# Row maxima in PSUM, GpSimd work split by graph, a DMA transpose, and two banks per PSUM read

**Profiler page.** How to read it: one execution, slowest core, us unless ns; L and a number is a source line. 1 busy time by engine, 2 the same in 40 slices (tenths; PEclk the granted TensorE clock), 3 DMA queues, 4 the chain that set the end, 5 groups by cost and what they waited for, 6 DMA issues and landing times.

```text
span 560.7 us, 10624 instructions
## 1 busy us (share of the span) xinstructions
PE 505.3 (90%) x3571; PEld 313.3 (56%) x3571; DVE 501.4 (89%) x1149; ACT 356.4 (64%) x888; POOL 274.6 (49%) x285
## 2 busy tenths in 40 slices
PE   7469999999999999999999999999999998998573
PEld 4245656565656565665656565656656565665341
DVE  3437789999999999999999999999999999997875
ACT  4224675858586775758585867757585858676542
POOL 0121465564646474654646464745546454653424
PEclk9869999999999999999999999999999999998876
DMA  8300202040311204040403012030403031100013
GB/s 267 104 1 1 77 2 75 2 133 1 91 41 34 101 1 131 0 131 0 131 0 100 30 27 104 0 131 0 131 0 131 0 91 41 58 1 0 0 58 113
DMA packets 27933, 32.80 MB, mean 58 GB/s; under 512 B 1401, under 2 KB 27906, under 8 KB 27906
## 3 DMA queue, kind: packets, MB, share of 16 engines
q1 hardware_dynamic: 27888, 32.46, 18.4%
q10 hardware_dynamic: 18, 0.00, 0.0%
HBM read 19.88 MB, written 12.58 MB: 58 GB/s over the span
## 4 chain that ended last, share of the span: by engine, by line
PE 40%; DVE 39%; issue 6%; POOL 2%; ACT 2%; DVEq 0%; POOLq 0%
PE ps L459 32%; DVE attmax L1103 6%; DVE x L1055 6%; DVE xq L1133 5%; DVE st L1060 5%; PE ps L465 4%; DVE mx L1099 3%; DVE w_in L1127 2%; PE ps L525 2%; DVE xt_lo L1073 2%; DVE masked L1093 2%; DVE masked L1094 2%; DVE st L931 1%; PE ps L541 1%; DVE mv L1184 1%
## 5 line engine op out<-in xcount | busy, mean ns | idle before, releaser
L459 PE MATMUL ps<-yw_hi,xt_hi 128*128 128x384 f16 (+1 forms) x384 | 125.6, 327 | 12.1 <-DVE y_lo L1043 12.1
L459 PE MATMUL ps<-yw_hi,xt_lo 128*128 128x384 f16 (+1 forms) x384 | 124.9, 325 | 0.0
L459 PE MATMUL ps<-yw_lo,xt_hi 128*128 128x384 f16 (+1 forms) x384 | 124.9, 325 | 0.0
L757 ACT ACTIVATE y_hi<-ps 128x384 f16<-128x384 f32 (+1 forms) x128 | 56.8, 480 | 76.6 <-PE ps L459 76.5
L762 ACT ACTIVATE ex<-masked,ebias,k_att 128x128 f32<-128x128 f32 x192 | 92.1, 484 | 7.7 <-DVE ebias L1106 7.7
L1346 POOL TENSOR_SCALAR ve<-mv 128x4 f32<-128x4 f32 (+1 forms) x33 | 14.1, 428 | 116.3 <-DVE mv L1184 80.3
L1043 DVE TENSOR_TENSOR y_lo<-ps,y_hi 128x384 f16<-128x384 f32 (+1 forms) x128 | 68.0, 545 | 1.9 <-ACT y_hi L757 1.7
L459 PEld LDWEIGHTS ps<-yw_hi,xt_hi 128*128 128x128 f16 x384 | 37.2, 97 | 44.5 <-DVE y_lo L1043 22.5
L1381 POOL TENSOR_TENSOR w_in<-x,brow 128x1536 f32<-128x1536 f32 (+1 forms) x17 | 55.6, 3274 | 0.0
L1410 POOL TENSOR_TENSOR xb<-x_t,b 128x1536 f32<-128x1536 f32 x16 | 55.1, 3441 | 0.0
L459 PE MATMUL ps<-xt_lo,a_hi 128*128 128x512 f16 x144 | 54.6, 379 | 0.0
(11 more groups left out here) (139 smaller groups left out, 1274.1 us busy)
## 6 DMA issues: line engine op xcount, KB each, us to landing
x_t<-x SPq DMA_DIRECT2D x16, 768.0 KB, 5.0
out<-w_in SPq DMA_DIRECT2D x15, 768.0 KB, 6.5
adj_t<-adj SPq DMA_DIRECT2D x16, 256.0 KB, 5.3
w_in<-L_gnn_W SPq DMA_DIRECT2D x6, 192.0 KB, 3.4
w_in<-L_gnn_W SPq DMA_DIRECT2D x2, 576.0 KB, 9.5
out<-w_in SPq DMA_DIRECT2D x4, 192.0 KB, 3.2
brow<-L_gnn_b SPq DMA_DIRECT2D x2, 192.0 KB, 7.3
brow<-L_ffn_bias SPq DMA_DIRECT2D x1, 192.0 KB, 7.6
```

The costliest lines, as they stand in the source:

```text
L459: mm = pe.matmul(acc, st, mv, start=(opens and n == 0), stop=(closes and n == len(pairs) - 1))
L757: nc.scalar.activation(y_hi[:, half, i, lo:hi], ring_w[n % 4][:, 0:hi - lo], ACT.Copy).then_inc(y_hi_done[n], 1)
```

**Timings so far.**

- Time, median of 3 runs: 561.84 us (558.96 to 562.14)
- Profiled execution, its time: 562.51 us
- Profiled execution, its span: 560.7 us
- Busy: PE: 505.3 us (90% of the span), 3571 instructions
- Busy: DVE: 501.4 us (89%), 1149 instructions
- Busy: ACT: 356.4 us (64%), 888 instructions
- Busy: POOL: 274.6 us (49%), 285 instructions
- Chain that ended last: PE 40%, DVE 39%, issue 6%, POOL 2%, ACT 2%
- Granted TensorE clock, mean: 0.966 of full speed
- DMA: 32.80 MB, mean 58 GB/s

**Reference program.**

```python
x = x + gnn(layernorm(x), adj, adj, W1, b1, W2, b2, W3, b3, W4, b4)
x = x + ffn(layernorm(x), weight_t, bias)

def gnn(x, sec, sen, ...):
    q, k = x @ W1.T + b1, x @ W2.T + b2
    att = q @ k.T / 28.0
    dia_att = softmax(where(sec == 0, NEG, att))
    prior_att = softmax(where(sec == 0, NEG, 2.0 * sec + 4.0 * sen))
    fusion_att = softmax(where(sec == 0, NEG, dia_att * prior_att))
    g_x1 = (fusion_att @ x) @ W3.T + b3
    no_self_att = softmax(where(sec == 1, NEG, att))
    g_x2 = (no_self_att @ g_x1) @ W4.T + b4
    return g_x1 + g_x2

def ffn(x, weight_t, bias):
    x_int8 = clip(round(x / 0.02), -128, 127)
    return (x_int8 @ weight_t) * (0.02 * 0.01) + bias
```

**Patch.** The change has four parts.

- The row maxima of the masked scores (`mx`) and the maxima made from them (`attmax`) lie in the PSUM bank of the scores and no longer in SBUF. The semaphore `scores_read` is now raised when the last of them has been read.
- POOL's instructions over four graphs (bias for the final sum, product of exponentials, bias for x1) become one instruction for each graph.
- The quantised rows are transposed from SBUF to SBUF by a DMA that SP issues. PE's twelve transposes and ACT's two copies from PSUM go away. SP issues the transpose first in a step, then the store, then the loads.
- ACT's and DVE's reads of the Y products, of the attention output and of the quantised layer's output take two banks by one instruction, and the two masked scores are made by one instruction. A semaphore is raised for each pair of products, so PE writes a pair again only when the whole pair has been read. The order of the work on ACT and DVE within a step changes with it.

```diff
         gt_bank = [ps[:, i, :] for i in (2, 1)]
         xt_bank = [ps[:, i, :] for i in (0, 1, 2)]
         s_bank = ps[:, 3, :]
+        mx = s_bank[:, 0:2 * G].rearrange("p (k g) -> p k g", k=2)
+        attmax = s_bank[:, 2 * G:4 * G].rearrange("p (k g) -> p k g", k=2)
 
 
...
             load(first, 0, 1)
             sp.dma_start(wq_in[:], Wq.rearrange("(c p) m -> p c m", p=P)).then_inc(wq_loaded, 16)
 
+            def quantised_t(t, count, graphs):
+
+                lo, hi = graphs
+                sp.wait_ge(ident_ready, 1)
+                sp.wait_ge(xq_done, count)
+                sp.wait_ge(z_ps[1], t - 2)
+                sp.dma_start_transpose(xqt[:, lo:hi].rearrange("p g c m -> p (g c) m"),
+                                       xq[:, lo:hi].rearrange("p g d -> p (g d)")).then_inc(xqt_loaded, 16)
+
             def step(t, half, b, c):
+                if c:
+                    quantised_t(t, t - 1, (0, G))
+                    g = t.value - 2
+                    for h in range(2):
+                        sp.wait_ge(out_done[h], t - 1)
+                    dst = out_dram[g] if isinstance(g, int) else \
+                        out_dram[bass.ds(g, 1)].rearrange("k n g d -> (k n) g d")
+                    sp.dma_start(dst, o_t[:, half]).then_inc(stored[half], 16)
                 if not (t.peeled and t.value + 2 >= NG):
 
 
                     sp.wait_ge(keep_done, t + 1)
                     sp.wait_ge(masked_done, t + 1)
                     load(t, half, 2)
-                if c:
-                    g = t.value - 2
-                    for i in range(G):
-                        sp.wait_ge(out_done[i], t - 1)
-                    dst = out_dram[g] if isinstance(g, int) else \
-                        out_dram[bass.ds(g, 1)].rearrange("k n g d -> (k n) g d")
-                    sp.dma_start(dst, o_t[:, half]).then_inc(stored[half], 16)
+
+            def store_group(g):
+                for h in range(2):
+                    sp.wait_ge(out_done[h], g + 1)
+                sp.dma_start(out_dram[g], o_t[:, g % 2]).then_inc(stored[g % 2], 16)
 
             def finish():
-                for g in (NG - 3, NG - 2):
-                    for i in range(G):
-                        sp.wait_ge(out_done[i], g + 1)
-                    sp.dma_start(out_dram[g], o_t[:, g % 2]).then_inc(stored[g % 2], 16)
+                t, t1, t2 = last(sp)
+                quantised_t(t, t - 1, (0, G))
+                store_group(NG - 3)
+                quantised_t(t1, t1 - 1, (0, G))
+                quantised_t(t2, t2 - 1, (0, 2))
+                sp.wait_ge(xqt_loaded, landed(t2, -1))
+                quantised_t(t2, t2 + 0, (2, G))
+                store_group(NG - 2)
                 for i in range(G):
-                    sp.wait_ge(out_done[i], NG)
+                    sp.wait_ge(out_last[i], 1)
                     sp.dma_start(out_dram[NG - 1, :, i], o_t[:, 1, i]).then_inc(stored[1], 16)
                 sp.wait_ge(stored[0], 16 * (NG // 2))
                 sp.wait_ge(stored[1], 16 * (NG // 2 + G - 1))
...
 
             def y_unit(half, n):
                 i, second = divmod(n, 2)
-                lo, hi = (D, D + Y2) if second else (0, D)
-                cols, rows = slice(lo, hi), slice(P * i, P * (i + 1))
+                cols, rows = slice(W * second, W * second + D + 1), slice(P * i, P * (i + 1))
                 pairs = []
                 for k in range(C):
                     pairs += [(xt_hi[:, half, k, rows], yw_hi[:, k, cols]),
                               (xt_hi[:, half, k, rows], yw_lo[:, k, cols]),
                               (xt_lo[:, half, k, rows], yw_hi[:, k, cols])]
-                product(ring_w[n % 4][:, 0:hi - lo], pairs).then_inc(y_ps[n], 1)
+                mm = product(ring_w[n % 4][:, 0:D + 1], pairs)
+                if second:
+                    mm.then_inc(y_ps[i], 1)
 
             def q_unit(half, j):
...
                 product(q_bank[j], pairs).then_inc(q_ps[j], 1)
 
             def z_unit(i):
-                product(ring_w[i][:, 0:D], [(xqt[:, i, k, :], wq[:, k, :]) for k in range(C)]
-                        ).then_inc(z_ps[i], 1)
+                mm = product(ring_w[i][:, 0:D], [(xqt[:, i, k, :], wq[:, k, :]) for k in range(C)])
+                if i % 2:
+                    mm.then_inc(z_ps[i // 2], 1)
...
 
             def o_unit(half, i):
                 f_pairs, pf_pairs = o_pairs(half, i)
-                product(ring_w[i][:, 0:D], f_pairs + pf_pairs).then_inc(o_ps[i], 1)
+                mm = product(ring_w[i][:, 0:D], f_pairs + pf_pairs)
+                if i % 2:
+                    mm.then_inc(o_ps[i // 2], 1)
 
             def transposes_x(t, b):
...
                     pe.wait_ge(xt_lo_done[k], t + 1)
                 for n in range(4):
                     if b and c:
-                        pe.wait_ge(x1_done[n], t - 1)
+                        pe.wait_ge(x1_done[n // 2], t - 1)
                     elif b:
-                        pe.wait_ge(y_lo_done[4 + n], t + 0)
+                        pe.wait_ge(y_lo_done[2 + n // 2], t + 0)
                     if first and n == 1:
                         pe.wait_ge(v_ready, 1)
                     if first and n == 2:
                         pe.wait_ge(prep_sb, 3 + 4 * C)
                     y_unit(half, n)
-                for n in (4, 5):
-                    pe.wait_ge(y_lo_done[n - 4], t + 1)
-                    y_unit(half, n)
-                if c:
-                    pe.wait_ge(xq_done, t - 1)
-                    quantised_t(0)
-                    quantised_t(1)
-                for n in (6, 7):
-                    pe.wait_ge(y_lo_done[n - 4], t + 1)
-                    y_unit(half, n)
+                for i in (2, 3):
+                    pe.wait_ge(y_lo_done[i - 2], t + 1)
+                    y_unit(half, 2 * i)
+                    y_unit(half, 2 * i + 1)
                 if first:
                     pe.wait_ge(a_ready, 1)
                 q_unit(half, 0)
 
             def z_units(t, units):
 
+                pe.wait_ge(xqt_loaded, landed(t, -1))
                 for n in units:
-                    pe.wait_ge(xqt_done[n // 2], t - 1)
-                    pe.wait_ge(y_lo_done[4 + n], t + 1)
+                    pe.wait_ge(y_lo_done[2 + n // 2], t + 1)
                     z_unit(n)
 
             def o_units(t, half, c):
 
                 pe.wait_ge(ft_done, t + 0)
                 pe.wait_ge(gt_lo_done, t + 0)
-                pe.wait_ge(y_lo_done[2 * G - 1], t + 0)
+                pe.wait_ge(y_lo_done[G - 1], t + 0)
                 for n in range(G):
                     if c:
-                        pe.wait_ge(out_done[n], t - 1)
+                        pe.wait_ge(out_done[n // 2], t - 1)
                     else:
-                        pe.wait_ge(y_lo_done[4 + n], t + 1)
+                        pe.wait_ge(y_lo_done[2 + n // 2], t + 1)
                     o_unit(half, n)
 
...
                 nc.scalar.activation(bound[:, 1], keep1[:], ACT.Identity, bias=neg_s[:],
                                      scale=KEEP).then_inc(bound_done, 1)
 
-            def y_high(t, half, n):
-                i, second = divmod(n, 2)
-                lo, hi = (D, D + Y2) if second else (0, D)
-                act.wait_ge(y_ps[n], t + 1)
-                nc.scalar.activation(y_hi[:, half, i, lo:hi], ring_w[n % 4][:, 0:hi - lo],
-                                     ACT.Copy).then_inc(y_hi_done[n], 1)
+            def y_high(t, half, i):
+                act.wait_ge(y_ps[i], t + 1)
+                nc.scalar.activation(y_hi[:, half, i].rearrange("p (h w) -> p h w", h=2)[:, :, 0:D + 1],
+                                     ring_2[i % 2][:, :, 0:D + 1], ACT.Copy).then_inc(y_hi_done[i], 1)
 
             def exps(t, kind):
...
                 if closes:
                     ins.then_inc(v2_done, 1)
 
-            def quantised_sb(t):
-                act.wait_ge(z_ps[G - 1], t - 2)
-                for h in range(2):
-                    act.wait_ge(xqt_ps[h], t - 1)
-                    nc.scalar.activation(
-                        xqt[:, 2 * h:2 * h + 2].rearrange("p g c m -> p (g c m)"),
-                        u_bank[h][:, 0:2 * D], ACT.Copy).then_inc(xqt_done[h], 1)
-
             def f_high(t):
                 act.wait_ge(fn_done, t + 0)
...
 
             def to_q0(t, half, b, c):
 
-                act.wait_ge(o_ps[G - 1], t - 1)
-                y_high(t, half, 0)
+                act.wait_ge(o_ps[1], t - 1)
                 if c:
 
                     act.wait_ge(nm2_done, t - 1)
                     act.wait_ge(xq_done, t - 2)
                     norm50(half, range(G))
+                y_high(t, half, 0)
+                if b:
+                    exps_att(t, DIA)
                 y_high(t, half, 1)
+                if b:
+                    exps_att(t, NOSELF)
                 y_high(t, half, 2)
                 if b:
-                    exps_att(t, DIA)
```

(174 more changed lines are left out.)

96 lines of the change are left out of this document (36 added, 60 removed).

**Effect.** The kernel now needs 0.66% more time.

The changed kernel took 564.95 us (median of 6 runs, 562.69 to 565.98) against 561.4 us before (6 runs, 558.96 to 562.14). The ratio is 1.0066, with a 95% interval of 1.0038 to 1.0093: slower by a little, and clear of noise. The profiled execution has a span of 562.3 us.

The account below looks back on a forecast made before the run. The prediction took the loop, about 30.4 us a step, to close through both PE and DVE, nearly always busy. It summed 562 - 7 (loop) + 2 (end) to about 557 us, and predicted 556 us, range 537 to 578 us.

Parts of the forecast that it names:

- gain of 0.5 us a step: Middle of the loop: 1.8 us of PE's losses removed against 1.3 us of waits returning; about 7 us over 14 steps.
- The first term: PE in the loop: waits of 0.68 and 0.31 us and transposes of 0.84 us go away, 1.8 us a step together.
- The 1.3 us: PE's new waits per step for whole Y pairs: the fifth product needs a long ACT copy and DVE subtraction after the normalisation.
- The other side: Second pair's subtraction late on DVE behind rounding and sums: pairs hold PE 1.5 us longer a step than estimated, about 575 us.
- attmax: DVE in the loop: 2.25 us falls to about 0.2 us with PSUM operand and POOL split, freeing about 2 us a step.
- GpSimd's split: POOL's split in the loop: with the PSUM operand, expected to bring attmax from 2.25 to about 0.2 us.
- The end of the kernel: Nothing hides the DMA transpose there, some 5 us against PE's 0.84 us and an ACT copy; 2 to 3 us returns.

**Why the prediction was wrong.**

**The main cause.** The change frees PE and DVE, and the new reading of the Y products takes it all back: with Y copied and subtracted bank by bank in the old order, and all the rest of the change kept, the kernel took 535.6 us instead of 565 us. So this one part costs 29 us, and the rest of the change is worth 26 us (561.4 - 535.6). In twelve steps of the changed kernel PE stands waiting for 29.0 us, 27.0 of them for the low parts of Y; in the run with the old reading its list of waits is empty.

**What in that part costs.** It is where the reads stand, more than their width. A pair is complete only when PE has made its second product, and the changed order sets the first copy behind the normalisation of the quantised rows on ACT (2.5 us), the first subtraction behind the clipping, and the second behind the rounding and the sums on DVE. PE then waits 1.68 and 0.56 us for banks. With one bank at a time at these same places the kernel took 565.8 us, no better than with pairs: PE waited less for the low parts of Y and more among the transposes of x. With the first copy moved ahead of the normalisation, the second ahead of the exponentials, and DVE's subtractions with them, it took 553.1 us, with pairs and with single banks alike. The rest of the old order is worth another 17.5 us with single banks (535.6 us); which of its moves brings them was not separated. With the old order and single banks, but PE waiting for both of a pair, it took 543.8 us: the joint release costs 8 us there. The pairs are thus not innocent. The old order has the normalisation between the two copies of the first pair, filling ACT's wait for GpSimd with the first one. A two-bank read cannot stand on both sides of it, and in the changed kernel the pair is complete, at 281.62 us, only as the normalisation begins, at 281.70.

**The step that failed.** The prediction set 1.8 us a step that PE loses in waits and transposes before, and that go away, against 1.3 us of new waits for the pairs, and so reckoned with a gain of 0.5 us a step. The first term was right: 14.1 us of waits and 8.2 us of transposes left PE in twelve steps, 1.86 us a step. (The transposes hold PE for 0.68 us and not 0.84, as the next product's start shows, but a further wait of 0.16 us went too.) The 1.3 us failed. Measured, PE's waits are 29.0/12 = 2.4 us a step, and each step became 0.57 us longer (31.47 against 30.90 us). The mechanism was right for the larger part: the fifth product's wait for a copy and a subtraction behind the normalisation. But that wait alone is 1.7 us a step in the mean, and 0.56 us for the second pair and 0.17 us among the transposes of x, which the 1.3 us did not count, come on top.

**The other side.** The prediction's strongest case against itself was that the second pair's subtraction comes late behind the rounding and the sums, 1.5 us a step, 575 us. That wait is real, but it is the smaller one, 0.56 us. The larger stands at the first pair, behind the normalisation.

**What was right.** attmax, an operation on eight numbers a row, was expected to fall from 2.25 to about 0.2 us, and took 0.23 us. Putting the maxima back in SBUF made the changed kernel 6.7 us slower (571.7 us). That is less than 2 us a step: DVE stood idle for 41 us in twelve steps of the changed kernel (377.6 - 336.2) against 8 us before, so it seems that most of what attmax freed became idle time. And the attmax wait was DVE's wait for GpSimd's add, as assumed. The operand in PSUM was enough to end it: with the maxima in PSUM but GpSimd's adds whole again, attmax took 0.23 us in the midst of an add of 3.45 us, where the kernel before, with its maxima in SBUF, needed 2.69 us in median. In the same run with whole adds the prior's mask, of two SBUF inputs, ran 3.88 us and ended half a microsecond behind an add of 3.43 us that had begun just before it. The Trainium skill, "SBUF — State Buffer", section "SBUF: two separate sides", says that a DVE operation with two SBUF inputs and a GpSimd operation that reads SBUF exclude each other for a whole instruction. The traces agree: beside whole adds of one run, 3.88 us with both inputs in SBUF, and 0.23 us for attmax with one of the two in PSUM.

**GpSimd's split** was counted only as a help to attmax, which did not need it. Its worth lies elsewhere: with whole instructions the changed kernel took 634.5 us, 70 us more. The whole adds then meet the mask (3.88 us instead of 0.92) and the clipping (1.61 us instead of 1.07, in one step each). In the kernel before, the mask starts 1.9 us ahead of the whole add and takes 0.74 us, so whole adds are this dear only at the changed kernel's places. What the split is worth with the old reading of Y was not run.

**The end of the kernel** was expected to be 2 to 3 us longer because nothing hides the DMA transpose there. From the last of the step marks to the end it became 4.2 us shorter (73.2 against 77.4 us). The transposes do stand in the chain that ended last, 2.70 and 2.75 us. But before, a subtraction of 0.69 us had taken 3.25 us at the end beside GpSimd's whole add; it took 0.82 us after. No run separated these two. The two errors have opposite signs: twelve steps became 6.8 us longer where 6 us less was forecast. That 565 us lies only 8 us above the forecast sum of 557 us is thus in part luck.

**Open.** No order of two-bank reads came under 553 us here; one further reordering took 555.0 us. Whether another could reach 535.6 us was not tried. The DMA transpose was not undone by itself.

**What to carry to other kernels.**

Before a buffer is released by two halves at a time, look up what stands between the reads of these halves in each engine's order: a joint read goes where the later half can be read, and every wait of the producer moves with it. Fewer and longer instructions did not help here: DVE's subtractions fell from 2 x 0.55 to 0.95 us, on an engine that then stood idle for 41 us in twelve steps, while PE waited for them. And a change of four parts that moves the time by less than 1% may hide a gain of almost 5%, as this one did: undo the parts one at a time.

**What the runs showed of the hardware.**

- PE's clock fell behind its longer waits. In the changed kernel with GpSimd's instructions whole again PE waited 2.27 us and, 17 us later, 2.22 us. In the stretches behind these two waits the granted clock was 0.59 and 0.61, a mix of the levels 1.2 and 2.4 GHz. The two matmuls with the waits, then the two stretches (us, busy PE, PEld, DVE, ACT, POOL with instructions, granted clock, DMA share, GB/s):

```profile
302.61 1.53 PE L490 MATMUL ps<-ident,xn 128*128 128x128 f32 x8 [2.27 <-DVE q_lo L1065]
...
319.56 0.34 PE L484 MATMUL ps<-yw_hi,xt_hi 128*128 128x385 f16 x1 [2.22 <-DVE y_lo L1034]
...
302.70:306.80 4.10, 4.10 (x17) 2.32 (x18) 2.91 (x5) 3.10 (x10) 0.00 (x0) 0.59 0.81 245
...
319.60:323.80 4.20, 4.20 (x16) 2.06 (x17) 4.20 (x11) 2.60 (x10) 1.94 (x2) 0.61 0.49 94
```

  Matmuls that had started every 0.16 us started every 0.32 us from 320.58 to 323.80. The changed kernel's waits, 1.9 us at most, left the clock at 1.00 over its twelve steps. So 53 us of waits came to 49 us more loop time than with 29 us of waits: 24 us of waiting, and 25 us of slower work.
- GpSimd's pieces have a price too: the add for the final sum took 3.45 us whole and 4.58 us as four pieces, in one step each, both beside DVE's work.
- A DMA transpose of the four graphs' rows, 128 x 1536 bf16, lands 3.7 us after its issue, one of half the size after 2.7 us, and SP's issue of it takes 1.45 us in a step of the loop.
